# A state-space layer on eight cores: where ScalarE computes the decays of a group

## The edit

`decays(h)` is split in two: `spans(h)`, the eight differences, and `decays(h)`, the Exp. The Exps of both halves of a group stand together at the end of ScalarE's tile k % 9 = 5. The differences of the even half are made at the end of tile k % 9 = 4, those of the odd half just ahead of the two Exps. Before, the odd half's decays stood at the end of tile k % 9 = 1 of the next group, and those of the last half behind the loop.

```diff
 def dec_at(k):
-    return [h for lag in (1, 2) for h in half_at(k, lag) if h % 2 == lag - 1]
+    return [i for h in half_at(k, 1) if h % 2 == 0 for i in (h, h + 1)]
...
-            def decays(h):
+            def spans(h):
                 act.wait_ge(cs_loaded[h % 2], 16 * (h // 2 + 1))
                 act.wait_ge(ecs_ready, 1)
                 for e in range(HALF_HEADS):
                     head, d = h * HALF_HEADS + e, decay[:, h % 2, e * P:e * P + P]
                     ins = nc.scalar.activation(d, d, ACT.Relu, bias=cs[:, head:head + 1], scale=-1.0)
                 ins.then_inc(span_ready, 1)
+
+            def decays(h):
                 act.wait_ge(span_ready, h + 1)
                 nc.scalar.activation(decay[:, h % 2, :], decay[:, h % 2, :], ACT.Exp, scale=-1.0).then_inc(dec_ready, 1)
...
                 for g in b_at(k, 0):
                     c_first_tap(g)
+                for h in half_at(k, 0):
+                    if h % 2 == 0:
+                        spans(h)
+                for h in dec_at(k):
+                    if h % 2:
+                        spans(h)
                 for h in dec_at(k):
                     decays(h)
...
             split_out_hi(4 * H1 + 1)
-            decays(H2)
             for t in range(4 * H2, 4 * H2 + 4):
```

## The computation

```python
hBC = silu(causal_conv(h @ in_proj.T, conv_w, conv_b))     # hid, B, C
A_cs = cumsum(-exp(A_log) * dt)                            # per chunk of 128 tokens
L = exp(segsum(A))                                         # L[i, j] = exp(A_cs[i] - A_cs[j]), i >= j
M = einsum('bcihn,bcjhn->bcijh', C, B) * L
Y_diag = einsum('bcijh,bcjhp->bcihp', M, hid * dt)
y = (Y_diag + Y_off + D * hid) * silu(gate)
out = groupnorm(y) @ out_proj.T
```

## The kernel as it stood

| | before |
|---|---|
| time, median of 3 runs (range) | 784.39 us (783.82 to 786.02) |
| the profiled execution: time, span | 782.89 us, 781.2 us |
| TensorE, VectorE, ScalarE, GpSimd busy | 96%, 66%, 64%, 57% |
| ScalarE differences, L714 | 128 of 390 ns, 39.0 us |
| ScalarE Exp, L717 | 16 of 1062 ns, 17.0 us |
| ScalarE table loads ahead of L717 | 16 of 1283 ns, 20.5 us |
| ScalarE table loads ahead of the Silu, L678 | 18 of 1283 ns, 23.1 us |
| VectorE hid_dt, L978, in tile k % 9 = 7 of the group of rows 1 | 349.76 to 350.03 us |
| last group, VectorE g_lo, L1085 | idle for 1.35 us before it, for g_hi of ScalarE |

### Profiler output for the unedited kernel

How to read it: one execution, slowest core, us unless ns; L and a number is a source line. 1 busy time by engine, 2 the same in 40 slices (tenths; PEclk the granted TensorE clock), 3 DMA queues, 4 the chain that set the end, 5 groups by cost and what they waited for, 6 DMA issues and landing times. The chain is left out here.

```text
span 781.2 us, 12112 instructions; the slowest of 8 cores (778.0 to 781.2 us)
## 1 busy us (share of the span) xinstructions
PE 749.7 (96%) x4374; PEld 645.2 (83%) x4374; DVE 515.3 (66%) x763; ACT 501.8 (64%) x807; POOL 447.2 (57%) x323
## 2 busy tenths in 40 slices
PE   6999999999999999999999999999999999996896
PEld 5778888888888888888888888888888888886784
DVE  2688666567665876677756866677756776578533
ACT  4857667584948567585839576666748585757440
POOL 3233866576655775675736765585747756478300
PEclk9999999999999999999999999999999999999999
DMA  7421053535362245335253326225353525115920
GB/s 199 130 94 45 27 109 101 103 82 119 81 125 68 63 74 134 69 81 123 81 122 81 75 62 146 62 64 122 82 121 83 105 61 132 41 31 133 333 99 13
DMA packets 36571, 75.69 MB, mean 97 GB/s; under 512 B 4512, under 2 KB 5024, under 8 KB 36512
## 3 DMA queue, kind: packets, MB, share of 16 engines
q1 hardware_dynamic: 36512, 74.92, 39.5%
HBM read 74.57 MB, written 0.33 MB: 96 GB/s over the span
## 5 line engine op out<-in xcount | busy, mean ns | idle before, releaser
L900 DVE SCALAR_TENSOR_TENSOR conv<-proj,par,conv 128x1023 f32<-128x1023 f32 (+2 forms) x216 | 276.6, 1281 | 109.7 <-ACT conv L672 104.6
L1148 PE MATMUL proj<-h_hi,w_hi 128*128 128x512 f32 x584 | 235.1, 403 | 1.1 <-DVE conv L900 0.9
L507 POOL TENSOR_TENSOR w_lo<-w_raw,w_hi 128x512 fp32r<-128x512 f32 x72 | 94.2, 1308 | 241.2 <-ACT w_hi L623 241.2
L1148 PE MATMUL proj<-h_hi,w_lo 128*128 128x512 f32 x584 | 230.9, 395 | 0.0
L1148 PE MATMUL proj<-h_lo,w_hi 128*128 128x512 f32 x584 | 230.6, 395 | 0.0
L672 ACT ACTIVATE conv<-proj,par 128x1024 f32<-128x1024 f32 x72 | 86.7, 1204 | 117.4 <-PE proj L1148 117.4
L528 POOL TENSOR_TENSOR hs_lo<-hs_f,hs_hi 128x896 fp32r<-128x896 f32 x63 | 135.7, 2153 | 5.1 <-ACT hs_hi L706 5.0
L1148 PEld LDWEIGHTS proj<-h_hi,w_lo 128*128 128x128 f32 x584 | 109.6, 188 | 26.4
L1148 PEld LDWEIGHTS proj<-h_hi,w_hi 128*128 128x128 f32 x584 | 109.7, 188 | 24.4 <-issue 1.7
L1148 PEld LDWEIGHTS proj<-h_lo,w_hi 128*128 128x128 f32 x584 | 109.9, 188 | 22.1
L678 ACT ACTIVATE conv<-conv 128x1024 f32<-128x1024 f32 x72 | 76.3, 1059 | 68.8 <-DVE conv L900 68.6
(11 more groups left out here) (166 smaller groups left out, 1162.3 us busy)
## 6 DMA issues: line engine op xcount, KB each, us to landing
w_raw<-in_w SPq DMA_DIRECT2D x72, 256.0 KB, 5.4
g_raw<-in_w SPq DMA_DIRECT2D x64, 256.0 KB, 4.3
wo_raw<-out_w SPq DMA_DIRECT2D x60, 256.0 KB, 3.5
f_raw<-w_ffn SPq DMA_DIRECT2D x11, 768.0 KB, 11.8
decay<-cs_rows SPq DMA_DIRECT2D x16, 512.0 KB, 8.3
xs<-x SPq DMA_DIRECT2D x4, 512.0 KB, 6.7
w_c<-in_w SPq DMA_DIRECT2D x8, 256.0 KB, 5.4
w_raw<-out_w SPq DMA_DIRECT2D x4, 256.0 KB, 7.2
```

The source lines that it names most:

```text
L507: nc.gpsimd.tensor_tensor(flat(w_lo[:, n % SPLIT_SLOTS, :, :]), w_raw[:, n % RAW_SLOTS, :], flat(w_hi[:, n % SPLIT_SLOTS, :, :]).bitcast(F ...
L900: nc.vector.scalar_tensor_tensor(dst[:, back:], src[:, 0:TOKENS - back], tap_col(g, ct, TAPS - 1 - back), dst[:, back:], ALU.mult, ALU.add)\
L1148: ins = nc.tensor.matmul(out_ap, lhs[a](i), rhs[b](i), start=j == 0, stop=j == len(products) - 1)
```

## Forecast, written ahead of the run

TensorE, busy for 96% of the span, was taken to bound the kernel. The terms summed as 784.4 + 16.8 - 4.8 - 1.5 = 794.9 us; the forecast was 794.5 us, range 787.5 to 798.5 us.

## Timing with the edit

Change in run time: +0.82%.

| | before | changed |
|---|---|---|
| time, median of 4 runs each | 784.96 us | 791.41 us |
| ratio, changed to before | | 1.0082 (95% interval 1.0054 to 1.011) |
| ScalarE busy, its instructions (slowest core) | 501.8 us, 807 | 479.3 us, 791 |

The kernel became slower by 0.8%, about 6.4 us by the ratio.

The account below looks back on a forecast made before the run.

Parts of the forecast that it names:

- the silu of tile 5 comes 2.7 us late, and TensorE waits 1.4 us: Tile after the sitting: 3.50 us more ScalarE work makes the silu 2.7 us later; against 1.24 us slack TensorE waits 1.4 us.
- VectorE's queue is late too, by which its `hid_dt` holds up the next transpose for 0.7 us more: Next transpose: `hid_dt` ends at 352.7 instead of 350.03, while the transpose would be ready at 352.0, adding 0.7 us.
- in all 2.1 us for each of eight groups, 16.8 us: All groups: the waits for the silu and `hid_dt` together cost 2.1 us in each of eight groups, 16.8 us.
- TensorE's wait for the second half's gate weights, behind ScalarE's burst in tile 1 of the next group, goes: 4.8 us: Second tile of a group: the burst before the odd half's gate goes, and TensorE's wait, 0.6 us eight times, 4.8 us.
- the end gives 1.5 us, since VectorE's queue sets it: End: the last sitting and its 4.9 us wait go, but VectorE's queue sets the next steps; 1.5 us gained.

## Review

### Why the prediction was right, and where its sizes were off

The forecast was 794.5 us, slower, with a range from 787.5 us; 791.41 us were measured, against 784.96 us before. Its mechanism holds: each group now has one longer burst of ScalarE (eight differences, a table load, two Exps, a table load) just ahead of the silu of tile 5, for which TensorE's transpose of that tile waits. That is the main cause: it cost TensorE 1.9 us in each middle group, and the burst that went gave back only 0.9. It is shown by moving only the differences. With the same Exps and the same saved loads, but both halves' differences made a tile earlier, so that 2.44 us less stands ahead of that silu, the kernel took 779.39 us, 0.6% less than the kernel before. With both halves' differences in the burst it took 802.82 us.

What TensorE lost is read below from the distance between the starts of its transposes of two successive tiles, against the kernel before.

- **Step: the silu of tile 5 comes 2.7 us late, and TensorE waits 1.4 us.** It came 2.29 us late and TensorE lost 1.11 us, near what the slack leaves: the silu used to end 1.24 us before its transpose, and 2.29 - 1.24 is 1.05 us. Both sizes were too large. The two Exps took 2.01 us together, not 2 x 1.06, and ScalarE's other instructions there overlapped a little more, with no gap between them.
- **Step: VectorE's queue is late too, by which its `hid_dt` holds up the next transpose for 0.7 us more.** It was 0.75 us. The wait is as foreseen, but that the size fits is partly luck: `hid_dt` was 2.27 us late and not 2.7, the first stop was smaller too, and the transpose starts 0.16 us behind the end of `hid_dt` and not at once.
- **Step: in all 2.1 us for each of eight groups, 16.8 us.** This is the term of the sum that was most mis-sized: on core 6 it was 1.9 us in each of the six middle groups, but 1.25 and 1.15 us in the first and the last, 14.0 us in all. A number read in one group was multiplied by eight.
- **Step: TensorE's wait for the second half's gate weights, behind ScalarE's burst in tile 1 of the next group, goes: 4.8 us.** Seven of the eight waits went, but each gave 0.9 us, 6.3 us in all. The 0.6 us of a wait is only the gap that the overlapping records of the matmuls leave; the distance between transposes shows the rest. The edit did one thing more here: ScalarE takes the silu first in the tile behind such a burst, and where the burst went, the silu went back behind the splits (in the fourth group it started at 296.43 us, ahead of `w_hi` at 298.24; now at 299.50, behind `w_hi` at 298.13). No run separates the two.
- **Step: the end gives 1.5 us, since VectorE's queue sets it.** The last transpose did start 4.45 us sooner, and then nearly all was given back: to the transpose of the final norm the cores won a median of 0.17 us (from 1.06 us won to 1.84 us lost). With the last half's differences and Exp put back behind the loop, in the kernel with the differences a tile earlier, the time stayed at 779.36 against 779.39 us. The prediction named VectorE's queue, but took its durations as fixed. Timeline of VectorE at the end, core 6, before:

```profile
711.91 2.49 DVE L1085 TENSOR_TENSOR g_lo<-g_raw,g_hi 128x512 fp32r<-128x512 f32 x2 [1.35 <-ACT g_hi L724]
714.33 2.30 DVE L985 SCALAR_TENSOR_TENSOR mix<-decay,cb 128x1024 f32<-128x1024 f32 x1
716.55 1.76 DVE L1036 SCALAR_TENSOR_TENSOR acc<-out_half,cols,acc 128x512 f32<-128x512 f32 x1
718.24 1.14 DVE L972 TENSOR_TENSOR hs_f<-turn,weight 128x512 f32<-128x512 f32 x2
...
728.74 1.48 DVE L1100 TENSOR_TENSOR y<-y,y_off 128x512 f32<-128x512 f32 x1
```

and in the changed kernel, same core:

```profile
718.67 3.50 DVE L1092 TENSOR_TENSOR g_lo<-g_raw,g_hi 128x512 fp32r<-128x512 f32 x2
722.10 2.30 DVE L992 SCALAR_TENSOR_TENSOR mix<-decay,cb 128x1024 f32<-128x1024 f32 x1
724.33 2.58 DVE L1043 SCALAR_TENSOR_TENSOR acc<-out_half,cols,acc 128x512 f32<-128x512 f32 x1
726.84 1.14 DVE L979 TENSOR_TENSOR hs_f<-turn,weight 128x512 f32<-128x512 f32 x2
...
739.25 0.69 DVE L1107 TENSOR_TENSOR y<-y,y_off 128x512 f32<-128x512 f32 x1
```

The gap of 1.35 us is closed, but two instructions, `g_lo` and `acc`, are 1.01 and 0.82 us longer, side by side with GpSimd's work, so that `hs_f` behind them comes 0.4 us later than before (counted from the last transpose but one, which lies 8.2 us later here). The Trainium skill, "GPSIMD Engine Reference", section "Key points", says that GpSimd shares its SBUF interfaces with VectorE and that VectorE's instructions with two SBUF inputs contend. The trace agrees: the sum `y<-y,y_off`, with two such inputs, took 1.48 us before, with GpSimd at work beside it, and 0.69 us in the changed kernel, with GpSimd idle but for the first 0.1 us. Beside GpSimd the same instruction can still differ: `g_lo` took 1.25 us apiece before and 1.75 us now, with GpSimd busy both times. As the line of `y` shows, other instructions further on became shorter, so the end has gains of this kind beside the losses.

TensorE then waited 2.7 us for `g_lo` and 4.0 us for `y_off` (2.5 us before), and ran slower behind the second wait. Windows of core 6 behind that wait, before and changed (length, busy times of TensorE, its weight loads, VectorE, ScalarE and GpSimd, then the granted clock, the DMA share and GB/s):

```profile
722.90:726.00 3.10, 3.04 (x26) 2.84 (x26) 1.17 (x5) 2.44 (x8) 0.79 (x2) 1.00 1.06 420
```

```profile
730.90:736.30 5.40, 5.40 (x26) 5.40 (x27) 1.13 (x4) 3.82 (x10) 2.73 (x3) 0.50 1.00 290
```

The same matmuls took 3.1 us at the full 2.4 GHz and 5.4 us at 1.2 GHz. This is not all loss, as the kernel before has slow stretches of its own: behind its wait of 4.9 us the transposes took 1.91 us instead of 1.06, the clock was 0.79 from 714.8 to 722.9 us, and it was 0.63 from 734.4 to 739.0 us.

- **Not foreseen:** the differences moved to tile 4 delay `w_hi` (ScalarE's high part of the next weights) and through it GpSimd's gating of the previous half, by which TensorE stops. In the kernel with only the even half's differences made a tile earlier this stop was 0.36 us in seven of eight groups, and that kernel took 0.16% more than the one before, about 1.3 us. In the changed kernel it does not add to the stop for the silu, which comes just behind it and is longer: the step from tile 4 to 5 holds 1.11 us in all.

The sum with the measured sizes, on core 6: 14.0 - 6.3 - 0.7 = 7.0 us, where the prediction's sum has 10.5 us (784.4 to 794.9) and its forecast of 794.5 us leaves 10.1; by the ratio of the runs it is 6.4 us. The loss in the groups was taken 2.8 us too large and the gain at the gates 1.5 us too small, which added up; the end was taken 0.8 us too favourable, which made up for a little.

### What to carry to other kernels

Work taken from a busy but not limiting engine was worth nothing as such. Ask what stands right behind the burst, and how late the limiting engine could take it: here 1.24 us of slack stood against a burst that ended 2.29 us later, and the saving of 16 table loads became a loss; with the differences moved out of the burst into the two tiles ahead it was a gain. Read losses on a pipelined engine from the distance of its repeated jobs and not from its gaps, and read more than one period before multiplying.

### What the runs showed of the hardware that was not expected

- With both halves' differences in the burst, TensorE stopped for about 2 us in each group. In five groups of core 0 the three microseconds behind the stop had 0.51 to 0.56 of the full clock; in a sixth, with the same stop, the clock stayed at 1.00. With stops of about 1 us, as the changed kernel has them, the granted clock was 1.00 from 60 to 700 us on cores 0 and 6.
- The same two VectorE instructions (`g_lo`, twice 128x512 with two SBUF inputs) took 2.49 or 3.50 us, with GpSimd busy beside them both times, and a sum of that shape took 1.48 us beside GpSimd and 0.69 us nearly without it; in a queue with no gaps, work that started earlier did not end earlier.
